# Graph aggregation and mixture of experts, fp32 on eight cores: gate weight as one eight-column operand, gate bias added on VectorE, gate rows turned by fp32r products, x_bias formed first

## The chip, the cores and the metric

One Trainium2 chip, all 8 cores, each with 512 of the 4096 rows; no core talks to another. The metric is the device time of one execution in microseconds, of the slowest core, as the median of several runs.

## The reference, cut to what matters

x and x2 are 4096 × 128, adj is 4096 × 4096 (used whole), all fp32.

```python
x = x + merge(conv(layernorm(x), adj, W1, b1), conv(x2, adj, W2, b2))   # @ Wm.T + bm
# conv: h = ax + (1 + eps) * ax with ax = adj @ x, then three times relu(h @ W.T + b)
f = layernorm(x)
shared = relu(relu(f @ sW1 + sb1) @ sW2 + sb2) @ sW3 + sb3
gates = softmax(f @ gW + gb)             # 4 experts
topv, topi = top_k(gates, 2)
topw = softmax(topv)
out_e = relu(relu(f @ eW1[e] + eb1[e]) @ eW2[e] + eb2[e]) @ eW3[e] + eb3[e]
x = x + shared + sum over the two chosen e of topw * out_e
```

The choice of the experts hangs on small differences of the gates, which is why the logits are computed with high and low parts.

## The kernel before

A core keeps 512 nodes as 4 tiles (T) of 128 (P), in two halves of 2 tiles (`Part`, `halves`). A product in fp32r is one pass of the array; an fp32 product is two records of TensorE in the trace. For precision without fp32 passes, operands are split into a high part (a copy rounded to fp32r) and a low part (the rest), and a product is hi·hi + lo·hi + hi·lo (lines 768, 771, 774 for the aggregation, 854 to 856 for the first expert layers).

**Aggregation**, up to some 54 us: adjacency chunks arrive by SyncE's DMA queue, ScalarE makes the high parts, VectorE the low parts, TensorE accumulates both branches (x normalised, and x2). GpSimd computes the reciprocal standard deviations of the layer norms (L334 to L351).

**SyncE's queue** issues in program order: adjacency and x, then bbc, bcol (bias_cols), brow, cst (consts with the identity, the selection matrix and small tables), w_plain in two pieces, x_bias (own rows of x), w_exp2, and then waits for the two stores of the output (L319).

**Tail.** Each engine has a list written out by hand (TENSOR_TAIL, SCALAR_TAIL, VECTOR_TAIL, GPSIMD_TAIL) of (half, step, index), which it goes through strictly in order; semaphores tie the engines together. Steps of a half: conv (three layers, L825; relu on ScalarE L435 for branch 0 and on VectorE L625 for branch 1); merge (L839), to which VectorE adds x_bias (L633); moments (L505) and aggregate (L509, L511); rstd on GpSimd (L334, L340); normalise (L517); features, the transposes of the normalised rows on TensorE (L847), from which ScalarE makes feat_hi (L461) and VectorE feat_lo (L651); logits (L864 to L868); mlp 0 to 4, the first layers of the shared MLP and of four experts (L854 to L856); mlp 5, the shared second layer (L825); mlp 6 and 7, the experts' second layers (64-column weights, L891), each with a relu on ScalarE (L435).

**Gates.** VectorE takes the maximum of the four logits straight from PSUM (`greatest`, L658), subtracts it (`less_greatest`, L663), ScalarE exponentiates (L472), VectorE sums (L668), inverts, ranks and forms the weights (L673 to L732), written to w_ext. TensorE transposes w_ext with the identity in fp32 (`gate_rows`, "rows", L901), ScalarE copies the result to wT (L483); TensorE spreads it by the selection matrix sel (L908), VectorE multiplies the experts' hidden rows (`pair`, L741), and TensorE forms the output (L922 with brow_ext, the last-layer biases, and L924), to which VectorE adds x1 (L748).

In VECTOR_TAIL the moments and the aggregate of half 1 stand ahead of the maximum of half 0, and the normalise of half 1 stands behind the sum of half 0. In TENSOR_TAIL the order around the change is: merge of half 1, logits of half 0, mlp 0 to 5 of half 0, features of half 1, mlp 6 of half 0, logits of half 1, mlp 0 and 1 of half 1, rows of half 0, mlp 2 of half 1, mlp 7 of half 0, mlp 3 to 6 of half 1, spread and out 0 of half 0, rows of half 1, mlp 7 of half 1, and the rest of the output.

The logits use PSUM bank W of the half, which mlp 3 writes afterwards, so mlp 3 waits until VectorE has read the logits (`softmax_step` 2). The logits of a tile are four products into four columns: ones times gate_bias (fp32, L864; gate_bias is a diagonal that VectorE forms at L563, ones a tile that GpSimd sets at L327), feat_hi times the gate columns of first_hi (L865) and of first_lo (L866), and feat_lo times those of first_hi (L868). GpSimd splits the first-layer weights with the gate columns (L353, L355) once w_plain and w_exp2 have landed, and then adds the merge bias to x_bias (L361).

## Time and profile before

| | |
|---|---|
| median of 3 runs | 84.38 us (84.38 to 84.54) |
| profiled execution | 84.08 us, span of its slowest core 82.3 us |
| cores | 81.5 to 82.3 us, granted TensorE clock 0.975 to 1.000 |
| TensorE busy, products | 75.6 us, 92% of the span, 383 instructions |
| VectorE busy | 55.6 us, 68%, 181 instructions |
| ScalarE busy | 51.8 us, 63%, 103 instructions |
| GpSimd busy | 28.4 us, 34%, 49 instructions |

The span is from the first to the last instruction of a core; the profiled execution's own time is 1.8 us longer, for what lies around it. Busy time counts records, which overlap on TensorE: the start of one record to the start of the next is the pace, the duration of one is longer. Loads of weights (PEld) and products (PE) are listed apart. "<-" after an idle time names what ended it. "128x8 f32" is partitions by elements. The chain view goes back from the last instruction and gives each piece only the time by which it carried the chain further.

### The profile page before, as it was taken

The page shows a single profiled execution, that of the slowest core. Times are in us where ns is not written, and L with a number is a line of the kernel's source. Part 1 is how long each engine was busy: PE and PEld are TensorE (multiplying, and loading weights), DVE is VectorE, ACT ScalarE, POOL GpSimd, SP SyncE. Part 2 cuts the span into 40 slices and gives each one's busy share as a digit, 9 for nine tenths or more (in the row PEclk, how much of TensorE's full clock was granted, in tenths as well). Part 3 has the DMA queues.
Part 4 walks back from the last instruction along what each step waited for, and adds up shares of the span by engine and source line. Part 5 has one row for each costly group of instructions (what it writes and reads, how often), then busy time and mean ns, then how long its engine had stood idle before and what let it go on. Part 6 is the DMA issues. An engine that isn't in the chain of part 4 may idle for free.

```text
span 82.3 us, 1220 instructions; the slowest of 8 cores (81.5 to 82.3 us)
## 1 busy us (share of the span) xinstructions
PE 75.6 (92%) x383; PEld 57.6 (70%) x383; DVE 55.6 (68%) x181; ACT 51.8 (63%) x103; POOL 28.4 (34%) x49
## 2 busy tenths in 40 slices
PE   4993799998999999999999999999999999999960
PEld 1330256785887888888888888999974895967850
DVE  1260389999979999799996987225476559466340
ACT  6033994597999999799999960044223359495300
POOL 5053005849986088550960001980004040000000
PEclk9999957999999999999999999999999999999998
DMA  1998999999999999899989971000000000000011
GB/s 23 254 184 253 308 249 369 325 324 337 263 355 315 351 300 338 286 369 310 301 300 284 302 274 64 12 0 0 0 0 0 0 0 0 0 8 0 4 64 64
DMA packets 6515, 14.79 MB, mean 180 GB/s; under 512 B 862, under 2 KB 1516, under 8 KB 6508
## 3 DMA queue, kind: packets, MB, share of 16 engines
q1 hardware_dynamic: 6508, 14.71, 57.5%
q8 instruction: 3, 0.05, 0.3%
q14 instruction: 4, 0.03, 0.1%
HBM read 14.44 MB, written 0.26 MB: 179 GB/s over the span
## 4 chain that ended last, share of the span: by engine, by line
PE 68%; DVE 14%; DMA 7%; ACT 5%; POOL 1%; SPq 1%; issue 1%
PE banks L768 15%; PE banks L774 15%; PE banks L771 14%; DMA adj_raw<-in_adj_dram 7%; PE banks L825 5%; DVE adj_lo L494 4%; PE banks L924 4%; DVE stats L525 3%; PE banks L891 3%; PE banks L839 2%; ACT adj_hi L380 2%; PE banks L854 2%; ACT z_raw L395 2%; DVE z_lo L540 1%; PE banks L856 1%; PE banks L855 1%
## 5 line engine op out<-in xcount | busy, mean ns | idle before, releaser
L768 PE MATMUL banks<-adj_hi,z_hi 128*128 128x512 f32 (+1 forms) x72 | 28.3, 393 | 2.3 <-ACT adj_hi L380 1.9
L771 PE MATMUL banks<-adj_hi,z_lo 128*128 128x512 f32 (+1 forms) x72 | 26.7, 371 | 0.0
L774 PE MATMUL banks<-adj_lo,z_hi 128*128 128x512 f32 (+1 forms) x72 | 26.7, 371 | 0.0
L768 PEld LDWEIGHTS banks<-adj_hi,z_hi 128*128 128x128 f32 x72 | 13.8, 192 | 6.9 <-issue 2.5
L500 DVE TENSOR_TENSOR adj_lo<-adj_raw,adj_hi 128x1024 fp32r<-128x1024 f32 x12 | 14.6, 1219 | 2.3 <-ACT adj_hi L388 2.2
L435 ACT ACTIVATE work<-banks,bcol 128x256 f32<-128x256 f32 x22 | 9.7, 475 | 10.2 <-PE banks L825 6.5
L774 PEld LDWEIGHTS banks<-adj_lo,z_hi 128*128 128x128 f32 x72 | 13.8, 191 | 2.8 <-DVE adj_lo L494 0.6
L771 PEld LDWEIGHTS banks<-adj_hi,z_lo 128*128 128x128 f32 x72 | 13.9, 193 | 2.2
L334 POOL TENSOR_TENSOR var<-mv,eps 128x4 f32<-128x4 f32 (+1 forms) x10 | 4.9, 495 | 28.9 <-DVE mv L511 28.8
L395 ACT ACTIVATE z_raw<-z_raw,shift,rstd 128x128 f32<-128x128 f32 x32 | 13.1, 480 | 0.0
L388 ACT ACTIVATE adj_hi<-adj_raw 128x1024 fp32r<-128x1024 f32 x12 | 12.1, 1047 | 0.6 <-DMA adj_raw<-in_adj_dram 0.6
L340 POOL TENSOR_TENSOR rstd<-var,mhalf 128x4 f32<-128x4 f32 (+1 forms) x10 | 11.8, 1180 | 0.2
L525 DVE BATCH_NORM_STATS2 stats<-z_raw 128x6 f32<-128x128 f32 x32 | 6.9, 275 | 2.3 <-DMA z_raw<-in_x_dram 2.3
L779 PE MATMUL banks<-idle 128*128 128x512 bf16 x17 | 7.3, 595 | 1.2 <-DVE idle L567 1.2
L494 DVE TENSOR_TENSOR adj_lo<-adj_raw,adj_hi 128x512 fp32r<-128x512 f32 x8 | 5.3, 680 | 4.4 <-ACT adj_hi L380 4.4
L825 PE MATMUL banks<-work,w_plain 128*128 128x256 f32 x28 | 7.8, 389 | 0.2
L380 ACT ACTIVATE adj_hi<-adj_raw 128x512 fp32r<-128x512 f32 x8 | 4.9, 625 | 4.7 <-DMA adj_raw<-in_adj_dram 4.6
L375 ACT ACTIVATE z_hi<-z_raw 128x512 fp32r<-128x512 f32 x8 | 5.0, 622 | 2.5 <-DMA z_raw<-in_x_dram 2.5
L825 PEld LDWEIGHTS banks<-work,w_plain 128*128 128x128 f32 x28 | 4.6, 190 | 1.4 <-ACT work L435 0.7
L540 DVE TENSOR_TENSOR z_lo<-z_raw,z_hi 128x512 fp32r<-128x512 f32 x8 | 5.4, 669 | 0.3 <-ACT z_hi L402 0.2
L535 DVE TENSOR_TENSOR z_lo<-z_raw,z_hi 128x512 fp32r<-128x512 f32 x8 | 5.5, 683 | 0.0
L779 PEld LDWEIGHTS banks<-idle 128*128 128x128 bf16 x17 | 2.1, 139 | 4.8 <-issue 3.5
(87 smaller groups left out, 89.1 us busy)
## 6 DMA issues: line engine op xcount, KB each, us to landing
adj_raw<-in_adj_dram SPq DMA_DIRECT2D x12, 512.0 KB, 15.3
z_raw<-in_x_dram SPq DMA_DIRECT2D x16, 256.0 KB, 10.9
adj_raw<-in_adj_dram SPq DMA_DIRECT2D x8, 256.0 KB, 8.0
w_plain<-in_weights_dram SPq DMA_DIRECT2D x1, 640.0 KB, 13.3
w_plain<-in_weights_dram SPq DMA_DIRECT2D x1, 512.0 KB, 14.7
x_bias<-in_own_x_dram SPq DMA_DIRECT2D x1, 256.0 KB, 13.6
out_dram<-y SPq DMA_DIRECT2D x2, 128.0 KB, 1.9
cst<-in_consts_dram SPq DMA_DIRECT2D x1, 201.0 KB
```

Of the source, the lines that this page charges most:

```text
L340: nc.gpsimd.tensor_tensor(rstd[:, slot, ts], var[:, slot, ts], mhalf[:, ts], ALU.pow).then_inc(rstd_sem, 1)
L388: nc.scalar.activation(adj_hi[:, c % HI_RING, :], adj_raw[:, c, :], ACT.Copy).then_inc(adj_hi_ready, 1)
L395: last = nc.scalar.activation(rows, rows, ACT.Identity, scale=rstd[:, g, t:t + 1], bias=shift[:, g, t:t + 1])
L435: return nc.scalar.activation(dst, src, ACT.Relu, bias=bcol[:, bias_col:bias_col + 1])
L494: nc.vector.tensor_tensor(adj_lo[:, c, cols], adj_raw[:, c, cols], adj_hi[:, c % HI_RING, cols].bitcast(F32), ALU.subtract).then_inc(adj_l ...
L500: nc.vector.tensor_tensor(adj_lo[:, c, :], adj_raw[:, c, :], adj_hi[:, c % HI_RING, :].bitcast(F32), ALU.subtract).then_inc(adj_lo_ready, 1)
L525: last = nc.vector.bn_stats(stats[:, g, t, :], z_raw[:, 0, T * g + t, :])
L768: nc.tensor.matmul(dst, zh, ah, start=start, stop=False)
L771: nc.tensor.matmul(dst, zl, ah, start=False, stop=False)
L774: return nc.tensor.matmul(dst, zh, al, start=False, stop=stop)
L779: nc.tensor.matmul(banks[:, 7, :], idle[:, 0:P], idle[:], start=True, stop=True)
L825: return nc.tensor.matmul(dst, wtile(w_plain, k), rhs, start=start, stop=stop)
```

## The change

- The gate columns of first_hi and first_lo are copied side by side into one operand gate_w of eight columns. A tile's logits are now feat_hi times gate_w (eight columns out) and feat_lo times its first four, two products a tile; first both tiles' feat_hi products, then a wait for feat_lo, then both feat_lo products. PSUM holds the two parts in separate columns.
- The bias product, the tile `ones` and the diagonal `gate_bias` are gone. A new DMA at the end of SyncE's loads spreads two columns of bias_cols (four rows, 8 bytes each) over all partitions, and two new VectorE steps add: `logits_lo` (low columns plus bias) and `logits` (high columns plus that), both from PSUM into SBUF, per half ahead of the maximum. Maximum and subtraction read SBUF. mlp 3 waits for the second add instead of the subtraction.
- ScalarE rounds the identity along with sel in one copy (384 columns instead of 256), and the gate rows are turned by an ordinary product of w_ext with the fp32r identity, not by the fp32 transpose.
- GpSimd adds the merge bias to x_bias before it splits the weights, and makes the two small copies into gate_w after the split.

```diff
--- before.py
+++ after.py
@@ -80,9 +80,9 @@
-    (0, "max", 0), (0, "less", 0), (0, "sum", 0), (1, "normalise", 0), (0, "inverse", 0), (0, "compare", 0),
+    (0, "logits_lo", 0), (0, "logits", 0), (0, "max", 0), (0, "less", 0), (0, "sum", 0), (1, "normalise", 0), (0, "inverse", 0), (0, "compare", 0),
-    (0, "kept_inverse", 0), (0, "weights", 0), (0, "weights_lo", 0), (1, "max", 0), (1, "less", 0), (1, "compare", 0),
+    (0, "kept_inverse", 0), (0, "weights", 0), (0, "weights_lo", 0), (1, "logits_lo", 0), (1, "logits", 0), (1, "max", 0), (1, "less", 0), (1, "compare", 0),
@@ -151,15 +151,17 @@
         cst = sb("cst", [P, C_COLS])
-        sel = sb("sel", [P, 2 * P], F32R)
+        id_sel = sb("id_sel", [P, 3 * P], F32R)
+        identity, sel = id_sel[:, C_ID:C_ID + P], id_sel[:, C_SEL:C_LOWER]
         bcol = sb("bcol", [P, B_COLS])
         brow_ext = sb("brow_ext", [P, P], F32R)
-        ones = sb("ones", [P, P])
-        gate_bias = sb("gate_bias", [P, NEXP])
+        gate_w = sb("gate_w", [P, 2 * NEXP], F32R)
+        gate_bias = sb("gate_bias", [P, NEXP, 2])
+        logit = sb("logit", [P, 2, T, NEXP])
         scale = sb("scale", [P, 2])
@@ -196,7 +198,7 @@
         def gate_ps(part):
-            return ps(GATE_BANK, part)[:, 0:HALF_T * NEXP].rearrange("p (t e) -> p t e", e=NEXP)
+            return ps(GATE_BANK, part)[:, 0:HALF_T * 2 * NEXP].rearrange("p (t k e) -> p t k e", k=2, e=NEXP)
 
@@ -204,7 +206,7 @@
         conv_weights_landed, weights_landed = sem("conv_weights_landed"), sem("weights_landed")
-        stored = sem("stored")
+        stored, gate_bias_landed = sem("stored"), sem("gate_bias_landed")
         adj_hi_ready, adj_lo_ready, adj_used = sem("adj_hi_ready"), sem("adj_lo_ready"), sem("adj_used")
@@ -215,7 +217,7 @@
         x_bias_ready = sem("x_bias_ready")
-        first_hi_ready = sem("first_hi_ready")
+        first_hi_ready, first_lo_ready = sem("first_hi_ready"), sem("first_lo_ready")
         partial_ready = [sem("partial_x_ready"), sem("partial_x2_ready")]
@@ -228,7 +230,7 @@
         feat_mm, feat_hi_ready, feat_lo_ready = of_halves("feat_mm"), of_halves("feat_hi"), of_halves("feat_lo")
-        gate_mm, pads_ready = of_halves("gate_mm"), sem("pads_ready")
+        gate_mm, logit_step, pads_ready = of_halves("gate_mm"), of_halves("logit_step"), sem("pads_ready")
         softmax_step, gate_exp, rank_step, weight_step, gate_ready = (
@@ -313,6 +315,8 @@
             sp.dma_start(w_exp2[:], w_exp2_in).then_inc(weights_landed, 16)
+            sp.dma_start(gate_bias[:], bias_cols[0:NEXP, B_GATE - 1:B_GATE + 1].partition_broadcast(P)
+                         ).then_inc(gate_bias_landed, 16)
             out_rows = out.rearrange("(p t) f -> p t f", t=T)
@@ -324,7 +328,6 @@
             nc.gpsimd.memset(zero[:], 0.0).then_inc(eps_ready, 1)
-            nc.gpsimd.memset(ones[:], 1.0).then_inc(pads_ready, 1)
             nc.gpsimd.memset(w_ext[:].bitcast(F32), 0.0).then_inc(pads_ready, 1)
@@ -349,18 +352,20 @@
                 nc.gpsimd.tensor_tensor(shift[:, g], neg_mean[:, g], rstd[:, g], ALU.mult).then_inc(shift_ready, 1)
-            pool.wait_ge(weights_landed, 32)
-            nc.gpsimd.tensor_copy(first_hi[:], w_plain[:, W_FIRST * P:W_COLS]).then_inc(first_hi_ready, 1)
-            pool.wait_ge(first_hi_ready, 1)
-            nc.gpsimd.tensor_tensor(first_lo[:], w_plain[:, W_FIRST * P:W_COLS], first_hi[:].bitcast(F32),
-                                    ALU.subtract).then_inc(pool_setup, 1)
-
-
             pool.wait_ge(own_x_landed, 16)
                                     ).then_inc(x_bias_ready, 1)
+            pool.wait_ge(weights_landed, 32)
+            nc.gpsimd.tensor_copy(first_hi[:], w_plain[:, W_FIRST * P:W_COLS]).then_inc(first_hi_ready, 1)
+            pool.wait_ge(first_hi_ready, 1)
+            nc.gpsimd.tensor_tensor(first_lo[:], w_plain[:, W_FIRST * P:W_COLS], first_hi[:].bitcast(F32),
+                                    ALU.subtract).then_inc(first_lo_ready, 1)
+            pool.wait_ge(first_lo_ready, 1)
+            gate_cols = slice(N_FIRST * P, N_FIRST * P + NEXP)
+            nc.gpsimd.tensor_copy(gate_w[:, 0:NEXP], first_hi[:, gate_cols].bitcast(F32)).then_inc(pool_setup, 1)
+            nc.gpsimd.tensor_copy(gate_w[:, NEXP:2 * NEXP], first_lo[:, gate_cols].bitcast(F32)).then_inc(pool_setup, 1)
 
@@ -428,7 +433,7 @@
             act.wait_ge(const_landed, 64)
-            nc.scalar.activation(sel[:], cst[:, C_SEL:C_LOWER], ACT.Copy
+            nc.scalar.activation(id_sel[:], cst[:, 0:C_LOWER], ACT.Copy
                                  ).then_inc(act_setup, 1)
@@ -553,15 +558,13 @@
                 dve.wait_ge(setup_step, 3)
-                dve.wait_ge(pads_ready, 3)
+                dve.wait_ge(pads_ready, 2)
                 nc.vector.scalar_tensor_tensor(out=brow_ext[0:WROWS], in0=brow_hi[:].bitcast(F32),
                                         ).then_inc(dve_setup, 1)
-                nc.vector.tensor_scalar(gate_bias[:], cst[:, C_ID:C_ID + NEXP], bcol[:, B_GATE:B_GATE + 1], None,
-                                        ALU.mult).then_inc(dve_setup, 1)
 
@@ -653,15 +656,27 @@
 
+            def logits_lo(part, _):
+                bias = gate_bias[:, :, 1].unsqueeze(1).to_broadcast([P, HALF_T, NEXP])
+                dve.wait_ge(gate_bias_landed, 16)
+                dve.wait_ge(gate_mm[part.half], 1)
+                nc.vector.tensor_tensor(logit[:, 1, part.ts], gate_ps(part)[:, :, 1], bias, ALU.add
+                                        ).then_inc(logit_step[part.half], 1)
+
+            def logits(part, _):
+                dve.wait_ge(logit_step[part.half], 1)
+                nc.vector.tensor_tensor(logit[:, 0, part.ts], gate_ps(part)[:, :, 0], logit[:, 1, part.ts], ALU.add
+                                        ).then_inc(logit_step[part.half], 1)
+
             def greatest(part, _):
-                dve.wait_ge(gate_mm[part.half], 1)
-                nc.vector.tensor_reduce(gm[:, 0, part.ts], gate_ps(part), AX_X, ALU.max
+                dve.wait_ge(logit_step[part.half], 2)
+                nc.vector.tensor_reduce(gm[:, 0, part.ts], logit[:, 0, part.ts], AX_X, ALU.max
                                         ).then_inc(softmax_step[part.half], 1)
                 dve.wait_ge(softmax_step[part.half], 1)
-                nc.vector.tensor_tensor(gd[:, part.ts], gate_ps(part), spread_tiles(gm[:, 0], part), ALU.subtract
-                                        ).then_inc(softmax_step[part.half], 1)
+                nc.vector.tensor_tensor(gd[:, part.ts], logit[:, 0, part.ts], spread_tiles(gm[:, 0], part),
+                                        ALU.subtract).then_inc(softmax_step[part.half], 1)
 
@@ -751,7 +766,7 @@
                 "partial": partial, "input": conv_input, "conv": conv, "merge": merge, "moments": moments_x1,
-                "aggregate": aggregate_x1, "normalise": normalise_x1, "features": features, "max": greatest,
+                "aggregate": aggregate_x1, "normalise": normalise_x1, "features": features, "logits_lo": logits_lo, "logits": logits, "max": greatest,
                 "less": less_greatest, "sum": exp_sum, "inverse": exp_inverse, "gates": gate_values, "compare": compare,
@@ -850,23 +865,21 @@
 
-                pe.wait_ge(pool_setup, 1)
+                pe.wait_ge(pool_setup, 2)
                 nc.tensor.matmul(dst, wtile(first_hi, j), feat_hi[:, part.cols], start=True, stop=False)
             def logits(part, _):
-                gate_cols = slice(N_FIRST * P, N_FIRST * P + NEXP)
-                pe.wait_ge(pool_setup, 1)
+                pe.wait_ge(pool_setup, 2)
                 pe.wait_ge(feat_hi_ready[part.half], 1)
                 for i, t in enumerate(part.tiles):
-                    dst = gate_ps(part)[:, i]
-                    nc.tensor.matmul(dst, ones[:], gate_bias[:], start=True, stop=False)
-                    nc.tensor.matmul(dst, feat_hi[:, tile_cols(t)], first_hi[:, gate_cols], start=False, stop=False)
-                    nc.tensor.matmul(dst, feat_hi[:, tile_cols(t)], first_lo[:, gate_cols], start=False, stop=False)
-                    pe.wait_ge(feat_lo_ready[part.half], 1)
-                    ins = nc.tensor.matmul(dst, feat_lo[:, tile_cols(t)], first_hi[:, gate_cols],
-                                           start=False, stop=True)
+                    nc.tensor.matmul(gate_ps(part)[:, i], feat_hi[:, tile_cols(t)], gate_w[:],
+                                           start=i == 0, stop=False)
+                pe.wait_ge(feat_lo_ready[part.half], 1)
+                for i, t in enumerate(part.tiles):
+                    ins = nc.tensor.matmul(gate_ps(part)[:, i, 0], feat_lo[:, tile_cols(t)], gate_w[:, 0:NEXP],
+                                           start=False, stop=i == HALF_T - 1)
                 ins.then_inc(gate_mm[part.half], 1)
@@ -876,7 +889,7 @@
 
-                    pe.wait_ge(softmax_step[part.half], 2)
+                    pe.wait_ge(logit_step[part.half], 2)
 
@@ -898,8 +911,7 @@
                     dst = ps(ROWS_BANK, part)[:, tile_cols(t - part.tiles[0])]
-                    ins = nc.tensor.transpose(dst, w_ext[:, t].bitcast(F32),
-                                              cst[:, C_ID:C_ID + P])
+                    ins = nc.tensor.matmul(dst, w_ext[:, t], identity, start=True, stop=True)
                 ins.then_inc(rows_mm[part.half], 1)
@@ -928,7 +940,7 @@
             pe.wait_ge(act_setup, 1)
-            pe.wait_ge(dve_setup, 4)
+            pe.wait_ge(dve_setup, 3)
             take(TENSOR_TAIL, {"last_chunks": last_chunks, "conv": conv, "merge": merge,
```

## Rows read from the trace of the kernel before

**Rows 1.** Page, part 4 (chain by engine); timeline of the end.

```profile
PE 68%; DVE 14%; DMA 7%; ACT 5%; POOL 1%; SPq 1%; issue 1%
...
79.48 0.42 DVE L748 TENSOR_TENSOR y<-banks,work 128x256 f32<-128x256 f32 x1 [0.81 <-PE banks L924]
```

**Rows 2.** Timeline (start us, us, engine, line), PE; last row: chain of waits.

```profile
64.16 1.13 PE L839 MATMUL banks<-w_plain,work 128*128 128x128 f32 x8
65.13 0.28 PE L864 MATMUL banks<-gate_bias,ones 128*128 128x4 f32 x2
66.17 0.36 PE L854 MATMUL banks<-feat_hi,first_hi 128*128 128x256 f32 x1
...
66.65 0.12 PE banks L856
```

**Rows 3.** Timeline, 66.5 to 68.9 us: VectorE, ScalarE, GpSimd, then PE.

```profile
66.54 0.13 DVE L658 TENSOR_REDUCE gm<-banks 128x2 f32<-128x8 f32 x1
...
66.70 0.17 DVE L663 TENSOR_TENSOR gd<-banks,gm 128x8 f32<-128x8 f32 x1
...
66.81 0.84 ACT L435 ACTIVATE work<-banks,bcol 128x256 f32<-128x256 f32 x2 [2.27 <-PE banks L856]
...
66.97 0.70 POOL L340 TENSOR_TENSOR rstd<-var,mhalf 128x2 f32<-128x2 f32 x1
...
67.53 0.21 ACT L472 ACTIVATE ge<-gd 128x8 f32<-128x8 f32 x1
...
67.78 0.16 DVE L668 TENSOR_REDUCE gm<-ge 128x2 f32<-128x8 f32 x1 [0.91 <-ACT ge L472]
...
67.85 0.59 DVE L517 TENSOR_SCALAR work<-work,mv,rstd 128x128 f32<-128x128 f32 x2
...
68.50 0.20 PEld L847 LDWEIGHTS banks<-cst,work 128*128 128x128 f32 x2 [0.27 <-DVE work L517]
```

**Rows 4.** Timeline, 69.3 to 71 us: VectorE's feat_lo and PE's logits of half 1.

```profile
69.39 0.42 DVE L651 TENSOR_TENSOR feat_lo<-banks,feat_hi 128x256 fp32r<-128x256 f32 x1
...
69.51 0.35 PE L864 MATMUL banks<-gate_bias,ones 128*128 128x4 f32 x2
...
69.72 0.25 PE L865 MATMUL banks<-first_hi,feat_hi 128*128 128x4 f32 x1
...
69.83 0.25 PE L866 MATMUL banks<-first_lo,feat_hi 128*128 128x4 f32 x1
...
70.61 0.36 PE L854 MATMUL banks<-feat_hi,first_hi 128*128 128x256 f32 x1
```

**Rows 5.** Timeline: gate steps of half 1 on VectorE and ScalarE.

```profile
70.79 0.17 DVE L658 TENSOR_REDUCE gm<-banks 128x2 f32<-128x8 f32 x1 [0.22 <-PE banks L868]
...
70.99 0.17 DVE L663 TENSOR_TENSOR gd<-banks,gm 128x8 f32<-128x8 f32 x1
...
71.98 0.20 ACT L472 ACTIVATE ge<-gd 128x8 f32<-128x8 f32 x1
...
74.33 0.17 DVE L732 TENSOR_TENSOR w_ext<-gw_norm,w_ext 128x8 fp32r<-128x8 f32 x1
```

**Rows 6.** Chain in order of time: transposes of half 1; timeline: two weight loads.

```profile
75.75 0.22 PE banks L901 x2
...
74.81 0.19 PEld L922 LDWEIGHTS banks<-brow_ext,wT 128*128 128x128 f32 x1
...
74.93 0.30 PEld L924 LDWEIGHTS banks<-w_plain,work 128*128 128x128 f32 x2
```

**Rows 7.** Timeline of GpSimd; page, part 3; waits of SyncE (total, times, longest us).

```profile
51.19 0.83 POOL L353 CAST first_hi<-w_plain 128x768 fp32r<-128x768 f32 x1 [8.47 <-DMA w_exp<-in_w_exp_dram]
...
53.91 1.27 POOL L361 TENSOR_TENSOR x_bias<-x_bias,bbc 128x512 f32<-128x512 f32 x1
...
q1 hardware_dynamic: 6508, 14.71, 57.5%
...
SPq L319 <- DVE y L748: 40.8, 2, 39.6
```

## The prediction

> **What bounds the kernel now.** I read the page first, then the chain that ended last in order of time, then the timeline of the last 20 us engine by engine. The chain says that TensorE holds 68% of the span, far ahead of VectorE's 14%, and the last step of the chain, the final add of VectorE at 79.48 us, stood idle 0.81 us for a product [rows 1]. So the end is set by PE's instruction stream, and a product taken out counts only where PE doesn't then wait for somebody else. Everything the change touches on PE lies in the tail after 64 us. There PE runs the two halves interleaved: merge of half 1 ends, then the logits of half 0 (65.13 to the next product at 66.17: 1.04 us), then the experts of half 0 [rows 2]. Between the halves stands one true dependency: PE's transposes of half 1 at 68.50 wait 0.27 us for VectorE's normalise, which started at 67.85 [rows 3]. From there on PE is dense: logits of half 1 from 69.51 to 70.61, 1.10 us, and then the experts [rows 4].
>
> **The logits on PE.** Before, a tile costs five passes of the array: two for the fp32 bias product, one each for hi·hi, hi·lo, lo·hi; two tiles make ten. One pass with four moving columns starts 0.11 us after the one before (69.72 to 69.83) [rows 4], and ten such are the 1.04 and 1.10 us above. After, a tile has two passes, one with eight columns and one with four. No row shows eight columns; the four-column pass takes 0.11 us and the 256-column one 0.12 [rows 2, 4], so eight must lie between: 0.11. Four passes make 0.45 us. PE thus frees 1.04 − 0.45 = 0.59 us in half 0, and 1.10 − 0.45 = 0.65 us in half 1 if nothing stops it.
>
> **Half 0: most of that is not kept.** The work behind it must still meet the transposes of half 1, and these hang on VectorE. PE would come to the experts at 65.58 and finish the shared one's products so that ScalarE's first relu starts at 66.22 instead of 66.81, both relus done at 67.06 [rows 3]. VectorE reaches the gate work no earlier than now, 66.54, since the moments of half 1 stand ahead of it in its order. It now has two more steps. Dependent small steps follow each other at 0.16 to 0.20 us (66.54 to 66.70; 70.79 to 70.99) [rows 3, 5]; two more at 0.19 are 0.37. The subtraction of the maximum then starts at 67.10 instead of 66.70 and ends at 67.27. The exponential on ScalarE, which today starts at 67.53 because two relus lie before it, starts at 67.30; the sum on VectorE starts 0.25 us after it, 67.55 (today 67.78). The normalise stands behind that sum, and needs GpSimd's rstd, ready at 66.97 + 0.70 = 67.67 [rows 3]. So it starts at 67.70, now bound by rstd, 0.15 us earlier than today's 67.85. PE's transposes start at 68.35. In between PE asks for the bank of the fourth expert product group three groups after 65.58, at 66.7 (each three passes of 0.12) [rows 2]; that bank is free only when the two adds have read it, at 66.91, so it waits some 0.2 us. That is paid out of the 0.59 and costs nothing, since the transposes are still later. Half 0 gives 0.15 us, not 0.59.
>
> **Half 1: most of it is kept.** Its logits start 1.01 us behind the transposes (68.50 to 69.51), so at 69.36. The two eight-column passes go at 69.36 and 69.47. The other two need feat_lo: VectorE's subtraction starts at 69.39 − 0.15 = 69.24 and takes 0.42, ready at 69.66. Before, the bias products covered this wait; that cover is gone. The passes go at about 69.71 and 69.82, and the first expert product at 69.93 instead of 70.61 [rows 4]. That is 0.68 us earlier: 0.15 handed on and 0.53 from here (0.12 of the 0.65 is lost to the wait for feat_lo).
>
> **Does it last to the end?** VectorE is free of half 0's weights at 70.57, today idle 0.22 us before the maximum; shifted by 0.15 it starts the first add at 70.42. With two more steps the subtraction starts at about 71.00, where it starts today (70.99) [rows 5]. ScalarE's exponential starts today at 71.98, behind two relus; these move with PE, so it wants to start at 71.30, and its input is ready at 71.17: 0.13 us to spare. The rest of the gate chain follows the exponential; its last step starts at 74.33 and ends at 74.50, while PE turns the rows of half 1 at 75.75 [rows 5, 6], so even a chain late by 1 us would not be seen by PE. The bank of the gates is wanted by the fourth expert long after the adds. I find no later wait of PE that doesn't move with it, so the whole 0.68 arrives at the end.
>
> **The rows turned by products.** Two transposes cost 0.22 us on the chain, 0.11 each; the fp32r load of the same 128 columns with a 128-column moving operand (brow_ext times wT) is followed by the next load after 0.12 us (74.81 to 74.93) [rows 6]. So the four in the tail cost between nothing and 0.04 us more. The far bound is an ordinary fp32 product of 128 columns: eight passes in 1.13 us, two to a product, 0.28 us each [rows 2], which would be 4 × 0.17 = 0.68 us more; on the side of a gain the bound is that all four passes vanish behind their neighbours, 4 × 0.11 = 0.44 us. I take zero, as the fp32r row is the nearest. By Part 4, "PE-mode transpose", of the page "TensorE: Matmul & The Clock Gate" of the Trainium skill, a transpose is a mode of its own, which its Terms call four times faster for FP32; were that factor lost here, the sum would be a loss of 0.64 us instead of a gain of 0.68.
>
> **What costs nothing, and its cover.** GpSimd: x_bias moves ahead of the split of the first-layer weights. It needs own_x, queued ahead of w_exp, for which GpSimd waits until 51.19 today; the add takes 1.27 us [rows 7]. x_bias is ready near 52.4 instead of 55.2, and is wanted at the merge of half 0 past 60; the split and two small copies (0.20 us each, like the small steps of rstd [rows 3]) end near 55.6, wanted by PE at 65.13 [rows 2]. Ten microseconds cover it. The memset and the VectorE product taken away, and ScalarE's selection copy widened by half, stand beside PE's aggregation. SyncE issues one more DMA, 512 pieces of 8 bytes, behind w_exp and ahead of the stores, for which it sits idle anyway, 39.6 us at the longest [rows 7]. Its landing is on VectorE's path at 66.54 only if very late. Estimate: 6508 packets took 57.5% of 16 engines' 82.3 us [rows 7], 0.116 us each; 32 to an engine make 3.7 us, so it lands near 55 us.
>
> **Sum.** −0.15 − 0.53 ± 0 = −0.68 us. The profiled execution took 84.08 us (span 82.3), so it would take 83.40; the median of the runs, 84.38, becomes 83.70. The profile lies 0.3 us under the median, so I subtract from the median. What a measurement here can tell from no change is 0.2%, 0.17 us.
>
> **Rivals.**
> 1. Only half 1 pays. If an added VectorE step costs 0.30 us or more instead of 0.19, the normalise is back at 67.85, or the wait for feat_lo takes 0.1 more: gain 0.40 to 0.53, time 83.85 to 84.0. For it: the steps read PSUM, and their rows scatter from 0.16 to 0.20. Chance 0.17.
> 2. Nothing arrives. The gate chain, now 0.37 us longer in each half, becomes what PE waits for, and the freed time is idle again: 84.4. For it: the 0.13 us at the exponential is thin. Against: 1.2 us stand between the chain's end and PE's rows [rows 5, 6]. Chance 0.07.
> 3. The turning by products is dear. At the fp32 price of 0.28 each it eats the gain exactly: 84.4, and from there on every further 0.1 us of a product makes the kernel 0.4 us slower than before. Against it: the fp32r load that is followed after 0.12. The factor of four of the Trainium skill's page "TensorE: Matmul & The Clock Gate" would add 4 × 0.33 = 1.32 us to the forecast, an estimate of 85.0. Chance 0.04, half of it on the slower side.
> 4. The bias lands late. Its place is VectorE's first gate step at 66.54, with the normalise of half 1 queued behind it. It decides from a packet cost of (66.54 − 51.19)/32 = 0.48 us, four times the mean. At 0.55 it lands at 68.8, the normalise starts 1.1 us later at 69.9, 2.05 later than today, and against half 1's 0.53 the kernel is 1.5 us slower: 85.9. For it: 8-byte pieces are far below the mean piece, and all come from the same few addresses. Chance 0.05.
> 5. More is kept (feat_lo doesn't hold the products, 0.12, and the rows save part of their 0.44): gain up to 0.98, 83.4. Chance 0.05.
>
> **Numbers.** My forecast, a gain of 0.55 to 0.85 us, has 0.62. The range 83.40 to 84.15 holds it with rivals 1 and 5 and leaves out 2, 3 and 4, 0.16, and some spread between runs. Faster by over 0.2%: 0.62 + 0.17 + 0.05 = 0.84; within: 0.07 + 0.02 = 0.09; slower: 0.05 + 0.02 = 0.07.
>
> **What the profile after would show.** Right: four products for the logits of a half, spaced 0.11 us in half 0 and with a gap of some 0.2 us in the middle in half 1; two adds of VectorE directly behind the moments of half 1; the normalise waiting for rstd at about 67.7; the expert products of half 1 from 69.9; two passes for a half's rows at 0.11 to 0.12 each; the last add near 78.8. Wrong: a DMA named as releaser of the first add; more than two records for the rows; the transposes of half 1 at or after 68.5; PE idle before the fourth expert of half 1; a change in the span before 64 us.

## The result and the profile after

The changed kernel took 83.70 us (median of 4 runs, 83.16 to 83.90) against 84.46 (84.38 to 84.97) of the kernel before, which has one run more here than in the table above: ratio 0.989, 95% interval 0.985 to 0.994. Timed again, beside other runs of the kernel before, it was 84.41 against 85.14, ratio 0.994, interval 0.991 to 0.997. Both intervals hold 0.992, a gain of 0.68 us.

The page of the changed kernel, its busy times, its chain by engine and its main DMA queue (packets, MB, share of 16 engines):

```profile
PE 73.9 (91%) x371; PEld 56.2 (69%) x371; DVE 56.1 (69%) x184; ACT 52.5 (65%) x103; POOL 26.2 (32%) x50
...
PE 66%; DVE 16%; DMA 7%; ACT 5%; issue 1%; POOL 1%; SPq 1%
...
q1 hardware_dynamic: 7036, 14.71, 59.3%
```

PE has 12 products fewer than before, VectorE 3 steps more, and the queue 528 packets more. TensorE still leads the chain, with two points less than before [rows 1].

The runs differ by more than the change is worth, so the comparison needs something steadier. **The tail** is the time from the first merge product of half 1 to the start of VectorE's last add. In the kernel before it is 79.48 − 64.16 = 15.32 us [rows 1, 2], and 15.31 to 15.33 on all eight cores. After, it is 14.64 to 14.65 on all eight. The difference is 0.68 us. Ahead of the tail no shift shows: the merge of half 1 starts between 63.58 and 64.35 us on the eight cores before, and between 63.27 and 64.19 after.

Half 0 after, timeline of the engines (start us, us, engine, line):

```profile
64.19 1.13 PE L854 MATMUL banks<-w_plain,work 128*128 128x128 f32 x8
...
65.07 0.36 PE L877 MATMUL banks<-gate_w,feat_hi 128*128 128x8 f32 x2
...
65.29 0.36 PE L881 MATMUL banks<-gate_w,feat_lo 128*128 128x4 f32 x2
...
65.52 0.36 PE L869 MATMUL banks<-feat_hi,first_hi 128*128 128x256 f32 x1
...
66.56 0.13 DVE L663 TENSOR_TENSOR logit<-banks,gate_bias 128x8 f32<-128x8 f32 x1
...
66.72 0.17 DVE L668 TENSOR_TENSOR logit<-banks,logit 128x8 f32<-128x8 f32 x1
...
66.94 0.19 PEld L869 LDWEIGHTS banks<-feat_hi,first_hi 128*128 128x128 f32 x1 [0.32 <-DVE logit L668]
...
66.99 0.70 POOL L343 TENSOR_TENSOR rstd<-var,mhalf 128x2 f32<-128x2 f32 x1
...
67.32 0.21 ACT L477 ACTIVATE ge<-gd 128x8 f32<-128x8 f32 x1 [0.33 <-DVE gd L678]
...
67.56 0.16 DVE L683 TENSOR_REDUCE gm<-ge 128x2 f32<-128x8 f32 x1 [0.27 <-ACT ge L477]
...
67.73 0.60 DVE L522 TENSOR_SCALAR work<-work,mv,rstd 128x128 f32<-128x128 f32 x2
...
67.76 0.60 PE L840 MATMUL banks<-work,w_plain 128*128 128x256 f32 x2
...
68.38 0.20 PEld L862 LDWEIGHTS banks<-cst,work 128*128 128x128 f32 x2 [0.43 <-DVE work L522]
```

Four passes stand where ten stood, 65.07 to 65.52 instead of 65.13 to 66.17 [rows 2]. Counted from the merge, the first expert product starts after 1.33 us instead of 2.01, so TensorE is 0.68 us ahead. What follows shows why this isn't kept: VectorE comes to the two adds at 66.56, and PE's weight load sits 0.32 us for the second of them, since the fourth group of the first layers writes their bank. At the products of mlp 5 TensorE is still 0.31 us ahead (67.76 − 64.19 = 3.57 us instead of 3.88). The exponential starts at 67.32 instead of 67.53, the normalise at 67.73 instead of 67.85 [rows 3], hard behind GpSimd's rstd (66.99 + 0.70 = 67.69). From the merge to the transposes it is 4.20 us instead of 4.34: 0.14 us kept.

How long does TensorE really wait at the transposes? Products of the kernel before, of mlp 5 (the last line) and of a like pair with its successor:

```profile
59.12 0.60 PE L825 MATMUL banks<-work,w_plain 128*128 128x256 f32 x2
59.55 1.05 PE L839 MATMUL banks<-w_plain,work 128*128 128x128 f32 x8
...
68.04 0.60 PE L825 MATMUL banks<-work,w_plain 128*128 128x256 f32 x2
```

Such a pair is followed by the next product after 0.43 us. Before, TensorE would by this have come to the transposes at 68.47, and they started at 68.50. So the 0.27 us in their row [rows 3] is idle time of the weight load, while the products still ran; TensorE itself lost about 0.03. After, it would have come at 67.76 + 0.43 = 68.19, and the transposes start at 68.39: 0.20 us lost. In both kernels they start 0.06 us behind the end of the normalise (68.44 and 68.33). The chain view of the changed kernel goes through the second add, the fourth group and mlp 5 here, not through the normalise, because it takes the products of mlp 5 to last until 67.76 + 0.60 = 68.36, which is longer than their pace.

Half 1 after, with the end:

```profile
69.28 0.42 DVE L654 TENSOR_TENSOR feat_lo<-banks,feat_hi 128x256 fp32r<-128x256 f32 x1
...
69.39 0.36 PE L877 MATMUL banks<-gate_w,feat_hi 128*128 128x8 f32 x2
...
69.76 0.38 PE L881 MATMUL banks<-gate_w,feat_lo 128*128 128x4 f32 x2
...
70.00 0.36 PE L869 MATMUL banks<-feat_hi,first_hi 128*128 128x256 f32 x1
...
70.97 0.17 DVE L678 TENSOR_TENSOR gd<-logit,gm 128x8 f32<-128x8 f32 x1
...
73.73 0.17 DVE L747 TENSOR_TENSOR w_ext<-gw_norm,w_ext 128x8 fp32r<-128x8 f32 x1
...
78.83 0.42 DVE L763 TENSOR_TENSOR y<-banks,work 128x256 f32<-128x256 f32 x1 [0.81 <-PE banks L936]
```

The logits take 0.61 us, 69.39 to 70.00, instead of 1.10 [rows 4]. The two pairs of passes start 0.37 us apart: feat_lo is ready at 69.28 + 0.42 = 69.70, and the second pair goes at 69.76. The subtraction of the maximum starts at 70.97, as early as before (70.99) in spite of two more steps, and the last gate step ends at 73.90 [rows 5].

### The profile page after: what moved, and what is told of

It is laid out like the page before. It is cut to its first block, busy times and chain, and to the rows that moved or that the text cites. A ratio compares the mean times of both kernels' runs of the same rounds, so it can differ in the third digit from the quotient of the medians.

```text
span 81.3 us, 1203 instructions; the slowest of 8 cores (80.5 to 81.4 us)
## 1 busy us (share of the span) xinstructions
PE 73.9 (91%) x371; PEld 56.2 (69%) x371; DVE 56.1 (69%) x184; ACT 52.5 (65%) x103; POOL 26.2 (32%) x50
## 3 DMA queue, kind: packets, MB, share of 16 engines
q1 hardware_dynamic: 7036, 14.71, 59.3%
## 4 chain that ended last, share of the span: by engine, by line
PE 66%; DVE 16%; DMA 7%; ACT 5%; issue 1%; POOL 1%; SPq 1%
PE banks L783 15%; PE banks L786 15%; PE banks L789 15%; DMA adj_raw<-in_adj_dram 7%; PE banks L840 5%; DVE adj_lo L499 4%; PE banks L936 4%; DVE stats L530 3%; PE banks L904 3%; PE banks L854 3%; ACT adj_hi L385 2%; ACT z_raw L400 2%; PE banks L869 2%; DVE mv L516 2%; DVE z_lo L545 1%; DVE stats L510 1%
## 5 line engine op out<-in xcount | busy, mean ns | idle before, releaser
L343 POOL TENSOR_TENSOR rstd<-var,mhalf 128x4 f32<-128x4 f32 (+1 forms) x10 | 10.3, 1033 | 0.2
L794 PE MATMUL banks<-idle 128*128 128x512 bf16 x17 | 6.2, 521 | 1.2 <-DVE idle L570 1.2
L628 DVE TENSOR_SCALAR work<-banks,bcol 128x256 f32<-128x256 f32 x6 | 2.9, 477 | 3.5 <-PE banks L840 3.5
```

What stands on the lines that cost most here:

```text
L343: nc.gpsimd.tensor_tensor(rstd[:, slot, ts], var[:, slot, ts], mhalf[:, ts], ALU.pow).then_inc(rstd_sem, 1)
```

## The experiments

All are edits of the changed kernel. The tail is the median of the eight cores; no core lies more than 0.02 us from it. "Features" is the start of the transposes of half 1, counted from the same merge product. no_adds, old_rows, undo_all, bias_ahead and xbias_late were executed once each, so of them only the tail is compared.

| kernel | features | tail | against the changed kernel |
|---|---|---|---|
| before | 4.34 | 15.32 | +0.68 |
| changed | 4.20 | 14.64 | |
| pad0: six passes more in half 0 | 4.34 | 14.78 | +0.14 |
| pad1: six passes more in half 1 | 4.20 | 15.13 | +0.49 |
| old_rows: fp32 transposes again | 4.20 | 14.69 | +0.05 |
| undo_all: these three | 4.34 | 15.31 | +0.67 |
| no_adds: without the VectorE adds | 4.20 | 14.64 | 0 |
| adds0: four steps more in half 0 | 4.93 | 15.38 | +0.74 |
| adds1: four steps more in half 1 | 4.20 | 14.65 | +0.01 |
| bias_ahead: bias DMA one place earlier | 4.20 | 14.64 | 0 |
| xbias_late: x_bias behind the split | 4.20 | 14.65 | +0.01 |
| hi_first: feat_hi products fill the wait | 4.20 | 14.46 | −0.18 |

**pad0 and pad1: TensorE's time given back, one half at a time.** The edit, with `== 1` in pad1:

```diff
                 pe.wait_ge(feat_hi_ready[part.half], 1)
+                if part.half == 0:
+                    for _ in range(6):
+                        nc.tensor.matmul(gate_ps(part)[:, 0], feat_hi[:, tile_cols(part.tiles[0])], gate_w[:],
+                                         start=True, stop=True)
```

> The changed kernel with six more eight-column passes of TensorE (about 0.66 us) ahead of the logits of half 0, overwritten by the real ones. The tail is counted from the first merge product of half 1 to the start of VectorE's last add: 15.32 us before, 14.64 after. My theory: in half 0 TensorE's freed time was mostly not kept, since the transposes of half 1 hang on VectorE's normalise; so giving the 0.66 us back costs only 0.10 to 0.15 us, tail 14.75 to 14.8, and the bank wait of the fourth first-layer group disappears. Rival (TensorE's work counts in full): tail 15.3.

> The changed kernel with the same six passes ahead of the logits of half 1. My theory: here the path is TensorE's own, and only the gap of some 0.2 us before the feat_lo products swallows part: 0.45 to 0.5 us more, tail 15.1. Rival (the gate chain on VectorE and ScalarE sets the end of half 1): tail 14.65 to 14.8. Rival (in full): tail 15.3.

Measured: 14.78 and 15.13. The same 0.66 us of passes costs 0.14 us in half 0 and 0.49 in half 1; the rival that counts it in full falls in both halves, and in half 1 also the one by which the gate chain sets the end. Of pad0, the timeline of the same place:

```profile
67.20 0.70 POOL L343 TENSOR_TENSOR rstd<-var,mhalf 128x2 f32<-128x2 f32 x1
...
67.76 0.21 ACT L477 ACTIVATE ge<-gd 128x8 f32<-128x8 f32 x1
...
68.00 0.16 DVE L683 TENSOR_REDUCE gm<-ge 128x2 f32<-128x8 f32 x1 [0.51 <-ACT ge L477]
...
68.08 0.59 DVE L522 TENSOR_SCALAR work<-work,mv,rstd 128x128 f32<-128x128 f32 x2
...
68.73 0.20 PEld L862 LDWEIGHTS banks<-cst,work 128*128 128x128 f32 x2 [0.27 <-DVE work L522]
```

Here rstd is ready at 67.90, but the normalise starts only at 68.08, behind the sum at 68.00, and the sum behind an exponential that two relus have pushed to 67.76: the order of the kernel before. The weight load of the transposes is idle for 0.27 us, as it was then [rows 3], and the wait for the bank of the fourth group is gone, as expected. TensorE alone wouldn't have been earlier by more than about 0.03 us either: in this trace the products of mlp 5 start at 68.27, so the transposes could start at 68.70 instead of 68.73. In time, pad0 had a ratio of 0.994 (0.990 to 0.999) to the kernel before and pad1 0.997 (0.994 to 1.000); these intervals overlap, and only the tails tell the two apart.

**adds0 and adds1: where VectorE's steps cost.** With `== 1` in adds1:

```diff
                 dve.wait_ge(logit_step[part.half], 2)
+                if part.half == 0:
+                    for step in range(4):
+                        nc.vector.tensor_scalar(logit[:, 0, part.ts], logit[:, 0, part.ts], 0.0, None, ALU.add
+                                                ).then_inc(logit_step[part.half], 1)
+                        dve.wait_ge(logit_step[part.half], step + 3)
                 nc.vector.tensor_reduce(gm[:, 0, part.ts], logit[:, 0, part.ts], AX_X, ALU.max
```

> The changed kernel with four more dependent small VectorE steps (adding zero, about 0.19 us each, 0.76 together) behind the two adds of half 0. My theory: the normalise of half 1 stands behind the sum of half 0 and had about 0.1 us to spare, so 0.6 to 0.7 us arrive at the end, tail 15.3. Rival (VectorE's gate steps are hidden behind TensorE in both halves): tail 14.65.

> The changed kernel with the same four steps in half 1. My theory: ScalarE's exponential of half 1 starts some 0.6 us later, the last gate step too, but TensorE turns the rows of half 1 about 1.2 us after that step today, so nothing arrives: tail 14.65 to 14.7. Rival (the gate chain of half 1 had become the bound by the two adds): tail 15.2 or more.

Measured: 15.38 (ratio in time 1.000, 0.996 to 1.004: the whole gain is gone) and 14.65. Of adds0:

```profile
67.47 0.17 DVE L668 TENSOR_TENSOR logit<-banks,logit 128x8 f32<-128x8 f32 x1
67.67 0.79 DVE L675 TENSOR_SCALAR logit<-logit 128x8 f32<-128x8 f32 x4
...
67.74 0.70 POOL L343 TENSOR_TENSOR rstd<-var,mhalf 128x2 f32<-128x2 f32 x1
...
68.50 0.16 DVE L678 TENSOR_REDUCE gm<-logit 128x2 f32<-128x8 f32 x1
...
69.21 0.59 DVE L522 TENSOR_SCALAR work<-work,mv,rstd 128x128 f32<-128x128 f32 x2
...
69.86 0.20 PEld L867 LDWEIGHTS banks<-cst,work 128*128 128x128 f32 x2 [1.16 <-DVE work L522]
69.86 0.44 PE L867 MATMUL banks<-cst,work 128*128 128x128 f32 x2 [0.76 <-DVE work L522]
```

rstd is there at 68.44, the normalise starts at 69.21, and PE's weight load has sat 1.16 us, its products 0.76. From the second add to the maximum it is 1.03 us (67.47 to 68.50), where it was 0.20: of the 0.83 more, 0.74 arrive, and 0.09 was to spare, where 0.1 was expected; the steps took a little more than the 0.76 us expected of them, and so did what arrived (0.6 to 0.7 expected). Of adds1, the same steps one half later, then the last gate step and PE's rows of half 1:

```profile
72.19 0.79 DVE L675 TENSOR_SCALAR logit<-logit 128x8 f32<-128x8 f32 x4
...
76.07 0.17 DVE L752 TENSOR_TENSOR w_ext<-gw_norm,w_ext 128x8 fp32r<-128x8 f32 x1
...
76.33 0.42 PE L919 MATMUL banks<-id_sel,w_ext 128*128 128x128 f32 x2
```

The chain now ends at 76.24, 0.09 us ahead of the rows, instead of 1.0 us ahead as in the changed kernel (73.90 to 74.90). Nearly all of its slack is used and nothing arrives. A fifth step, some 0.19 us, would have been more than the 0.09 left; that wasn't tried.

**no_adds.** The maximum reads the high columns from PSUM, and the fourth group waits for the subtraction, as before. The low part of the gate weights and the bias are left out.

```diff
-    (0, "logits_lo", 0), (0, "logits", 0), (0, "max", 0), (0, "less", 0), (0, "sum", 0), ...
+    (0, "max", 0), (0, "less", 0), (0, "sum", 0), ...
...
-                nc.vector.tensor_reduce(gm[:, 0, part.ts], logit[:, 0, part.ts], AX_X, ALU.max
+                nc.vector.tensor_reduce(gm[:, 0, part.ts], gate_ps(part)[:, :, 0], AX_X, ALU.max
```

> The changed kernel without the two VectorE adds: the maximum reads the high columns straight from PSUM, so the low part of the weights and the bias are left out of the logits. My theory: in half 0 the normalise of half 1 is bound by GpSimd's rstd either way and starts at most 0.05 us earlier, in half 1 nothing hangs on the adds: tail 14.6 to 14.65. Rival (each add costs its 0.19 us on the path): tail 14.3 or less.

Measured: 14.64, features at 4.20. What bounds the normalise then is named in its own row, with VectorE idle ahead of it:

```profile
67.41 0.70 POOL L343 TENSOR_TENSOR rstd<-var,mhalf 128x2 f32<-128x2 f32 x1
...
67.58 0.16 DVE L683 TENSOR_REDUCE gm<-ge 128x2 f32<-128x8 f32 x1 [0.28 <-ACT ge L477]
...
68.15 0.60 DVE L522 TENSOR_SCALAR work<-work,mv,rstd 128x128 f32<-128x128 f32 x2 [0.40 <-POOL rstd L343]
```

So the two adds are free in both halves, in half 0 because rstd comes last, by the 0.09 us that adds0 shows.

**old_rows.**

```diff
-                    ins = nc.tensor.matmul(dst, w_ext[:, t], identity, start=True, stop=True)
+                    ins = nc.tensor.transpose(dst, w_ext[:, t].bitcast(F32), cst[:, C_ID:C_ID + P])
```

> The changed kernel with the gate rows turned by the fp32 transpose again. The trace of the changed kernel shows 0.17 us for a pair on the chain where the transposes took 0.22. So the tail should be 0.10 us longer, 14.74. As I had forecast it (no difference): 14.64. A dear product would make it shorter: 14.0 at the fp32 price.

Measured: 14.69, half of what the chain suggested. The chain of the changed kernel, its pair of half 0 (that of half 1 has the same 0.17):

```profile
70.95 0.17 PE banks L914 x2
```

Against 0.22 each before [rows 6] that is 0.05 us a pair. The timelines of PE show that the pair of half 0 gave nothing. First the changed kernel, then old_rows:

```profile
70.79 0.33 PE L914 MATMUL banks<-id_sel,w_ext 128*128 128x128 f32 x2
...
71.47 0.65 PE L904 MATMUL banks<-work,w_exp 128*64 128x256 f32 x4
```

```profile
71.23 0.38 PE L914 MATMUL banks<-cst,w_ext 128*128 128x128 f32 x2
...
71.89 0.65 PE L904 MATMUL banks<-work,w_exp 128*64 128x256 f32 x4
```

From the first row product to the 64-column group it is 0.68 us in the one and 0.66 in the other; both groups stand 7.28 us behind the merge (which starts at 64.61 in old_rows). In half 1 the same group follows at 11.06 us behind the merge in the changed kernel and at 11.11 in old_rows. The 0.05 us comes from the pair of half 1 alone. Why there and not here stays open. The expected fp32 price is ruled out: a pair has two records, not four. The Trainium skill's factor of four for FP32 in transpose mode (page "TensorE: Matmul & The Clock Gate", section "Terms") doesn't show between the two kinds tried: the fp32 transpose is 0.05 us a pair slower on the chain than the fp32r product. No run here turned the rows by an fp32 product.

**undo_all.** pad0, pad1 and old_rows together, the adds kept.

```diff
+                for _ in range(6):
+                    nc.tensor.matmul(gate_ps(part)[:, 0], feat_hi[:, tile_cols(part.tiles[0])], gate_w[:],
+                                     start=True, stop=True)
-                    ins = nc.tensor.matmul(dst, w_ext[:, t], identity, start=True, stop=True)
+                    ins = nc.tensor.transpose(dst, w_ext[:, t].bitcast(F32), cst[:, C_ID:C_ID + P])
```

> The changed kernel with the six extra passes in both halves and the rows turned by the transpose again: all of TensorE's savings given back, the VectorE adds kept. If the three parts add up as they did one by one (0.14, 0.49 and 0.05 us over the tail of 14.64) and the adds cost nothing, the tail is that of the kernel before, 15.32. If something else in the change had a part (the moved x_bias, the DMA, the adds), it differs by that.

Measured: 15.31 (15.31 to 15.33). 0.14 + 0.49 + 0.05 = 0.68: the parts add up within 0.01 us, and the rest of the change, which this run keeps, moves the tail by no more than that.

**bias_ahead and xbias_late.** The DMA of the bias moved ahead of that of w_exp; the x_bias add moved behind the two gate copies.

```diff
+            sp.dma_start(gate_bias[:], bias_cols[0:NEXP, B_GATE - 1:B_GATE + 1].partition_broadcast(P)
+                         ).then_inc(gate_bias_landed, 16)
             sp.dma_start(w_exp2[:], w_exp2_in).then_inc(weights_landed, 16)
```

```diff
             nc.gpsimd.tensor_copy(gate_w[:, NEXP:2 * NEXP], first_lo[:, gate_cols].bitcast(F32)).then_inc(pool_setup, 1)
+            pool.wait_ge(own_x_landed, 16)
+            pool.wait_ge(const_landed, 64)
+            nc.gpsimd.tensor_tensor(by_tile(x_bias[:]), by_tile(x_bias[:]),
+                                    bbc[:, 0:P].unsqueeze(1).to_broadcast([P, T, P]), ALU.add
+                                    ).then_inc(x_bias_ready, 1)
```

> The changed kernel with the DMA of the gate bias issued one place earlier, ahead of w_exp. It measures what 512 pieces of 8 bytes cost the queue: the bias landed 20.1 us after its issue, near 59.3, in the changed kernel, against about 55 in my estimate. If the pieces hold the queue, w_exp lands some 5 to 8 us later and GpSimd's split of the first-layer weights ends near 60 to 64, still ahead of 65.0 where TensorE wants it: tail 14.65 and an idle wait of GpSimd for w_exp of several us. If they only land late themselves, w_exp lands as before, GpSimd's split ends near 57.

> The changed kernel with the x_bias add behind the weight split and the two gate copies again. It ends near 57 instead of 54, still over 3 us ahead of the merge of half 0: tail 14.64 and the features of half 1 at 4.20 behind the merge. Rival (x_bias had been part of the gain): longer by what it waits.

Neither moves the tail. The changed kernel's issue of the bias on SyncE:

```profile
39.24 1.86 SPq L318 DMA_DIRECT2D gate_bias<-in_bias_cols_dram  x1
```

Its landing and that of w_exp, issued just ahead of it at 38.28, from the view of the DMAs (KB, us from issue to landing):

```profile
w_exp<-in_w_exp_dram SPq DMA_DIRECT2D x1, 128.0 KB, 14.5
...
gate_bias<-in_bias_cols_dram SPq DMA_DIRECT2D x1, 4.0 KB, 20.1
```

GpSimd in bias_ahead:

```profile
51.10 1.29 POOL L357 TENSOR_TENSOR x_bias<-x_bias,bbc 128x512 f32<-128x512 f32 x1 [7.42 <-DMA x_bias<-in_own_x_dram]
58.42 0.82 POOL L361 CAST first_hi<-w_plain 128x768 fp32r<-128x768 f32 x1 [6.03 <-DMA w_exp<-in_w_exp_dram]
```

The bias lands at 39.24 + 20.1 = 59.3, 6.6 us behind w_exp. With it ahead, GpSimd waits 6.03 us for w_exp, and starts the split at 58.42. So the 512 pieces of 8 bytes hold the queue: from the landing of x_bias just ahead of 51.10 to that of w_exp just ahead of 58.42 are 7.3 us, with 128 KB of w_exp in it, or at most 0.23 us for each piece if every engine has 32 of them. The engines aren't busy meanwhile: in the changed kernel their mean busy share is 0.02 from 53 to 57 us.

These rows are of core 0, and not every core is like it. In bias_ahead the same distance is 7.3 to 7.7 us on cores 0 to 3 and 1.5 to 3.2 us on cores 4 to 7. The bias lands between 59.3 and 59.8 us on all eight cores of the changed kernel's first profile, but in after_again only on four near 60; on core 6 it is issued at 40.15 and lands at 53.5:

```profile
gate_bias<-in_bias_cols_dram SPq DMA_DIRECT2D x1, 4.0 KB, 13.3
```

Over the twelve profiles with this DMA it lands at 52.6 to 54.4 us on 38 of the 96 cores and at 57.7 to 60.9 on the other 58. What decides between the two stays open. In bias_ahead on core 0 the split ends near 61.5, still 3.5 us ahead of the logits. In xbias_late the add started at 57.60, the merge of half 0 took it up at 62.10.

**hi_first: the version that the traces point to.** The gap before the feat_lo passes of half 1 is filled with the first two products of the shared expert's first layer, which need feat_hi alone.

```diff
+                if part.half == 1:
+                    dst = ps(MLP_BANK[0], part)
+                    nc.tensor.matmul(dst, wtile(first_hi, 0), feat_hi[:, part.cols], start=True, stop=False)
+                    nc.tensor.matmul(dst, wtile(first_lo, 0), feat_hi[:, part.cols], start=False, stop=False)
                 pe.wait_ge(feat_lo_ready[part.half], 1)
...
+                if part.half == 0 or j > 0:
                     nc.tensor.matmul(dst, wtile(first_hi, j), feat_hi[:, part.cols], start=True, stop=False)
                     nc.tensor.matmul(dst, wtile(first_lo, j), feat_hi[:, part.cols], start=False, stop=False)
```

> The changed kernel with the two feat_hi products of half 1's first first-layer group moved in front of the wait for feat_lo, ahead of the two feat_lo products of its logits. My theory: the gap of TensorE before those products (0.26 us in the changed kernel) is filled with work that would follow anyway, 0.15 to 0.25 us arrive at the end: tail 14.4 to 14.5, time 0.2 to 0.3% under the changed kernel. Rival (the first add of half 1 or a later wait takes it): tail 14.64.

Measured: 14.46, the ratio to the kernel before 0.990 (0.987 to 0.994). PE of hi_first in half 1:

```profile
69.74 0.35 PE L878 MATMUL banks<-gate_w,feat_hi 128*128 128x8 f32 x2
69.95 0.36 PE L882 MATMUL banks<-feat_hi,first_hi 128*128 128x256 f32 x1
...
70.27 0.28 PE L886 MATMUL banks<-gate_w,feat_lo 128*128 128x4 f32 x2
70.41 0.36 PE L872 MATMUL banks<-feat_lo,first_hi 128*128 128x256 f32 x1
```

The two feat_hi products (the first at 69.95) stand between the two pairs, and no gap is left. It beats both kernels in the tail, by 0.18 and 0.86 us; in the time alone 0.18 us over the changed kernel can't be told from nothing.

**after_again.** The changed kernel, unedited.

> The changed kernel itself once more, timed beside the others on one chip, to narrow its ratio to the kernel before: 0.68 us of 84.4 is 0.992. The tail should repeat at 14.64 on all cores.

Measured: tail 14.64 (14.64 to 14.66), ratio 0.994 (0.991 to 0.997).

## Why the prediction was right

Its sum was −0.15 for half 0, −0.53 for half 1 and nothing for the rows; the runs showed −0.14, −0.49 and −0.05. The total of 0.68 came out to the hundredth because misses of opposite sign met, not because each term was that good. That the median is the forecast 83.70 is luck too: it stands against 84.46, not against the 84.38 from which the forecast was counted.

- Half 0, right: TensorE frees 0.68 us up to the first expert product, 0.59 by the passes, as in the sum, and 0.09 because the first pass stands 0.88 us behind the merge instead of 0.97. It keeps 0.14. The mechanism is the one given: behind it the normalise of half 1 is bound by GpSimd's rstd. pad0 shows the 0.14, no_adds that the adds don't bind, adds0 that they would have from 0.09 us more. At the fourth group the weight load waited 0.32 us instead of 0.2. That this cost nothing is worked out and not shown by a run of its own: rstd and the normalise, which ends at 68.33, don't hang on the fourth group. One reading was wrong without harm: the 0.27 us at the transposes, taken as TensorE's wait, was its weight load's, and TensorE lost some 0.03 us. The sum goes by the start of the normalise, so it didn't use the 0.27.
- Half 1, right in kind, sized 0.04 us too large. The four passes need 0.61 us with the wait for feat_lo in the middle, where the sum had 0.57; the pairs start 0.37 us apart instead of 0.35, and the next product follows after 0.24 instead of 0.22.
- The lasting of the gain, right: adds1 shows that ScalarE's and VectorE's gate chain has about 1 us of slack before PE's rows of half 1. The 0.13 us given as the margin at the exponential wasn't the one that counts: with it used up in adds1, the end didn't move.
- The rows, a miss of a term: taken as zero, worth 0.05 us, from the pair of half 1 alone.
- The landing of the bias, a miss without cost: 59.3 to 59.8 us instead of 55 in the first profile. The step that failed is the mean packet time of 0.116 us as the price of a piece of 8 bytes. That is how long a packet keeps its engine; the pieces came up to 0.23 us apart, with the engines nearly idle, and on some cores at no more than 0.10 (3.2 us in 32 pieces). The distance to VectorE's wait at 66.56 was 7 us, not 11.5, and the piece cost stood nearly half way to the 0.48 us from which that rival decides.
- x_bias and the moved setup, right: bias_ahead and xbias_late shift it by microseconds and the tail stays. In the changed kernel x_bias was ready at 53.88 and the last gate copy at 56.94, over a microsecond later than forecast (52.4 and 55.6), within the cover.

## What to carry to other kernels

Time taken out of the bound engine counts only up to the next wait that hangs on somebody else: the same six passes were worth 0.14 us ahead of a dependency through VectorE and GpSimd and 0.49 us behind it. Before a saving is summed, go to the first true wait behind it and ask who comes last there once the engine is early; then look for the gap that the shorter work uncovers, since that is where the next improvement lies (0.18 us here). An idle weight load isn't yet a waiting TensorE: before, 0.27 us of the one were about 0.03 us of the other. Measure a small change in the stage that it touches, between two instructions of the trace, when that stage repeats to 0.02 us and the whole time doesn't.

## What the runs showed of the hardware

- The tail of 14.6 us repeats within 0.02 us of its median on all cores, in every profile of every kernel, while the part ahead of it doesn't: the merge of half 1 starts between 63.27 and 64.19 us on the eight cores of the changed kernel's first profile, and between 63.75 and 65.05 in that of after_again. The scatter of the times lies ahead of the tail, where the loads from memory are; what there makes it wasn't tried.
- A DMA of 4 KB in 512 pieces of 8 bytes held the queue for about 7 us on some cores and for 1.5 to 3.2 us on others, in the same profile (bias_ahead). In all twelve profiles the two cores of a pair (0 and 1, 2 and 3, 4 and 5, 6 and 7) were alike in this. The Trainium skill, page "DMA: Bandwidth & Descriptors", section "Bandwidth", says that transfers under 64 KB are dominated by their descriptors. The trace agrees: on core 0 of the changed kernel these 4 KB landed 6.6 us behind w_exp, and w_exp, 128 KB, 0.3 us behind x_bias.
